# Spreading router weights by 32-row matmuls of 392 columns in two row groups

## The diff under test

The transposes that make combT are twice as many and half as wide: each turns two tiles (64 columns) into 64 rows, so that the 392 tokens of one chunk and half share one group of 32 rows. A spread becomes one matmul of 32 rows and 392 columns; the two halves lie in neighbouring row groups and are issued one after the other, once both products of the pair before are done. The second bias becomes one 32-row matmul for each half. The places of `first`, `second` and the work between shift accordingly, and the router's logits are put in the order of tiles that the new layout wants.

```diff
--- before.py
+++ after.py
@@ -58,6 +58,7 @@
 HEADS, DH = 4, 32
 HID = HEADS * DH
 E, FF = 8, 64
+SR = 4 * E
 KC = 2.0 ** 14
 NP = E // 2
 XS = 2.0 ** 6
@@ -182,7 +183,7 @@
         w1_16 = sb("w1_16", [P, 2, NP, 2 * FF], F16)
         b2_hi = sb("b2_hi", [P, C])
         b2_h16 = sb("b2_h16", [P, C], F16)
-        b2_16 = sb("b2_16", [P, NQ, C], F16)
+        b2_16 = sb("b2_16", [P, C], F16)
 
 
         xf = [sb(f"xf{i}", [P, HW]) for i in range(2)]
@@ -754,10 +755,7 @@
                 prep(v.tensor_scalar(b2_hi[:], b2_hi[:], b2part_sb[:, 0:1], None, ALU.mult))
                 prep(v.scalar_tensor_tensor(out=b2_32, in0=b2_32, scalar=b2part_sb[:, 1:2], in1=b2_hi[:],
                                             op0=ALU.mult, op1=ALU.add))
-                prep(v.memset(b2_16[:], 0.0))
-                for q in range(NQ):
-                    rows = slice(q * 4 * E, (q + 1) * 4 * E)
-                    prep(v.tensor_copy(b2_16[rows, q, :], b2_32[rows, :]))
+                prep(v.tensor_copy(b2_16[:], b2_32))
 
                 v.memset(mark[:], 0.0).then_inc(w_ready, 1)
 
@@ -929,10 +927,10 @@
                 for h in range(2):
 
                     dve.wait_ge(r_mm, a.n * 2 + h + 1)
-                    t = slice(h * NT // 2, (h + 1) * NT // 2)
+                    low, full = (x[:].rearrange("p (j h) e -> p h j e", h=2)[:, h] for x in (lgl, lg))
                     ps = pt[h][0:TL, 0:NT // 2 * 2 * E].rearrange("p (t k) -> p t k", k=2 * E)
-                    step(v.tensor_copy(lgl[:, t, :], ps[:, :, E:2 * E]))
-                    step(v.tensor_tensor(lg[:, t, :], ps[:, :, 0:E], lgl[:, t, :], ALU.add))
+                    step(v.tensor_copy(low, ps[:, :, E:2 * E]))
+                    step(v.tensor_tensor(full, ps[:, :, 0:E], low, ALU.add))
                 step(v.tensor_reduce(m1, lg[:], AX.X, ALU.max))
                 step(v.tensor_tensor(oh1[:], lg[:], bc(m1, E), ALU.is_equal))
                 step(v.tensor_tensor(oh1[:], oh1[:], order, ALU.mult))
@@ -1254,10 +1252,17 @@
                 pe.wait_ge(comb_done, m.n + 1)
                 flat = comb[:].rearrange("p t k e -> p (t k e)")
                 dst = py[:, 0:CK].bitcast(F16)
-                for n in range(2 * NCK):
-                    last = nc.tensor.transpose(dst[:, n * TL:(n + 1) * TL], flat[:, n * P:(n + 1) * P],
+                for n in range(NCK * NQ):
+                    rows = slice(n // (2 * NQ) * 2 * SR, (n // (2 * NQ) + 1) * 2 * SR)
+                    col = n % (2 * NQ) * TL
+                    last = nc.tensor.transpose(dst[rows, col:col + TL], flat[:, n * 2 * SR:(n + 1) * 2 * SR],
                                                ident16[0:TL, 0:TL])
                 last.then_inc(ct_t, 1)
+
+            def share_rows(ck, h):
+
+                g = ck // 2 * 2 + h
+                return slice(g * SR, (g + 1) * SR)
 
             def second(m, ck, p):
 
@@ -1271,10 +1276,10 @@
                         o = h * HALF + ck * CK
                         mm(out_y[h][:, 0:CK], tokid[:], split2[m.par][:, o:o + CK], start=True, stop=False,
                            skip_group_check=True)
-                    for q in range(NQ):
-                        for h in range(2):
-                            mm(out_y[h][:, q * TL:(q + 1) * TL], b2_16[:, q, :],
-                               combT[m.par][:, h, ck * TL:(ck + 1) * TL], start=False, stop=False, skip_group_check=True)
+                    for h in range(2):
+                        rows = share_rows(ck, h)
+                        mm(out_y[h][:, 0:CK], b2_16[rows, :], combT[m.par][rows, ck % 2, :], start=False, stop=False,
+                           skip_group_check=True)
 
                 pe.wait_ge(hg_ready, (m.n * NCK + ck) * 2 * NP + 2 * p + 2)
                 for h in range(2):
@@ -1298,30 +1303,41 @@
                                   start=(part == 0), stop=(part == 1))
                     last.then_inc(h_mm, 1)
 
-                for j in range(2 * NP):
+                def spread(p):
+                    if ck > 0 or p > 0:
+
+                        pe.wait_ge(hg_ready, (m.n * NCK + ck) * 2 * NP + 2 * p)
+                    if ck == 0 and p == 0:
+
+                        pe.wait_ge(ct_done, m.n + 1)
+                    for h in range(2):
+                        rows = share_rows(ck, h)
+                        mm(pw[h][:, 0:CK], sel_sb[rows, ck // 2 * 2 + h, p, :], combT[m.par][rows, ck % 2, :], start=True, stop=True
+                           ).then_inc(b_mm, 1)
+
+                def beside(j):
                     if j in between:
                         between[j]()
+
+                for p in range(NP):
+                    beside(2 * p)
                     if m is None:
+                        beside(2 * p + 1)
                         continue
-                    p, h = j // 2, j % 2
-                    if j < 2:
-                        first(j)
-                    if 1 <= j < 2 * NP - 1:
-                        first(j + 1)
-                    if ck > 0 or j >= 2:
-
-                        pe.wait_ge(hg_ready, (m.n * NCK + ck) * 2 * NP + j - 1)
-                    if ck == 0 and j == 0:
-
-                        pe.wait_ge(ct_done, m.n + 1)
-                    for q in range(NQ):
-                        last = mm(pw[h][:, q * TL:(q + 1) * TL], sel_sb[:, q, p, :],
-                                  combT[m.par][:, h, ck * TL:(ck + 1) * TL], start=True, stop=True)
-                    last.then_inc(b_mm, 1)
-                    if h == 1 and p > 0:
+                    if p == 0:
+                        first(0)
+                        beside(1)
+                        first(1)
+                    spread(p)
+                    if p < NP - 1:
+                        first(2 * p + 2)
+                    if p > 0:
+                        beside(2 * p + 1)
                         second(m, ck, p - 1)
-                    elif h == 1 and before is not None:
+                    elif before is not None:
                         second(m, before, NP - 1)
+                    if p < NP - 1:
+                        first(2 * p + 3)
 
             def finish(m, ck):
                 if m is not None:
```

## The computation

```python
logits = tokens @ router_w.T
probs = softmax(logits)
rw, re = top_k(probs, 2); rw = rw / rw.sum(-1)
combine = zeros((N, 8)).at[arange(N)[:, None], re].set(rw)
out = tokens
for e in range(8):
    h = gelu(tokens @ w1[e] + b1[e])
    y = h @ w2[e] + b2[e]
    out = out + combine[:, e:e + 1] * y
```

## Baseline

| | before |
|---|---|
| median of 3 runs | 786.51 us (785.83 to 787.56) |
| profiled execution | 786.21 us, span 784.4 us |
| TensorE (PE) busy | 663.3 us, 85%, 7032 matmul records |
| weight load (PEld) busy | 405.9 us, 52% |
| VectorE (DVE) busy | 500.4 us, 64% |
| ScalarE (ACT) busy | 422.3 us, 54% |
| GpSimd (POOL) busy | 242.9 us, 31% |
| chain that ended last | PE 59%, DVE 16%, ACT 13%, issue 4%, POOL 4% |
| mean granted TensorE clock | 0.944 of full speed |

### Profiler output for the unedited kernel

The page is one execution under the profiler, slowest core; times in us unless marked ns, Lnnn a source line. Parts: engine busy times, 40 slices in busy tenths (PEclk is TensorE's granted clock), DMA queues, the critical chain, the costliest instruction groups (busy, mean ns, idle before and its releaser), DMA issues.

```text
span 784.4 us, 17364 instructions
## 1 busy us (share of the span) xinstructions
PE 663.3 (85%) x7032; PEld 405.9 (52%) x7032; DVE 500.4 (64%) x1178; ACT 422.3 (54%) x761; POOL 242.9 (31%) x382
## 2 busy tenths in 40 slices
PE   0666797799889997899889997999889988994795
PEld 0444565465556565556556555656546555553342
DVE  6655346775678567866677576865777567355653
ACT  1233463665476656565566546566556547554442
POOL 1133433332350524243252325152343235122000
PEclk9985699899999999999999999999999999996698
DMA  6450205020501214120510232120511000100011
GB/s 180 89 127 1 45 6 126 1 41 6 120 11 43 44 37 96 42 45 3 130 29 15 46 78 53 42 46 7 125 42 29 18 7 2 42 2 1 15 28 41
DMA packets 6511, 36.48 MB, mean 47 GB/s; under 512 B 1248, under 2 KB 1824, under 8 KB 5536
## 3 DMA queue, kind: packets, MB, share of 16 engines
q1 hardware_dynamic: 5152, 28.96, 16.6%
q0 software_dynamic: 1280, 6.42, 3.5%
HBM read 21.19 MB, written 6.42 MB: 35 GB/s over the span
## 4 chain that ended last, share of the span: by engine, by line
PE 59%; DVE 16%; ACT 13%; issue 4%; POOL 4%; DMA 2%; SPq 0%; DVEq 0%; ACTq 0%; POOLq 0%
PE pz L1297 9%; PE py L1281 6%; PE pc L1281 5%; PE pt L1156 5%; PE pc L1110 4%; PE pc L1144 4%; PE pt L1071 4%; ACT split L565 4%; ACT hid L607 3%; PE pb L1207 2%; PE pc L1318 2%; ACT L607 2%; PE pt L1247 2%; PE pb L1318 2%; DVE ss L830 2%
## 5 line engine op out<-in xcount | busy, mean ns | idle before, releaser
L607 ACT ACTIVATE hid<-pz 128x392 f32<-128x392 f32 x256 | 122.7, 503 | 71.4 <-PE pz L1297 69.1
L1297 PE MATMUL pz<-split,w 128*128 128x392 f16 x512 | 129.7, 340 | 23.2 <-ACT hid L607 14.7
L457 POOL TENSOR_TENSOR split_tok<-xln,split_tok 98x512 f16<-98x512 f32 x64 | 78.3, 1249 | 125.1 <-ACT split_tok L556 125.1
L980 DVE TENSOR_TENSOR hg<-pb,hid 128x392 f32<-128x392 f32 x128 | 72.1, 564 | 41.2 <-PE pb L1318 25.0
L980 DVE TENSOR_TENSOR hg<-pc,hid 128x392 f32<-128x392 f32 x128 | 71.9, 561 | 36.0 <-ACT hid L607 23.7
L438 POOL TENSOR_TENSOR xp<-xf,xp 64x784 f16<-64x784 f32 x30 | 48.1, 1634 | 146.2 <-ACT xp L514 146.2
L1297 PEld LDWEIGHTS pz<-split,w 128*128 128x128 f16 x512 | 35.6, 99 | 86.6 <-ACT hid L607 53.0
L575 ACT ACTIVATE expk<-pt 98x512 f32<-98x512 f32 x64 | 37.4, 596 | 54.8 <-PE pt L1156 54.8
L450 POOL TENSOR_TENSOR res<-res,cg 128x392 f32<-128x392 f32 x32 | 31.5, 1016 | 110.5 <-DVE cg L920 110.5
L1281 PE MATMUL pc<-hg,all 128*64 128x392 f32 x256 | 56.7, 522 | 9.0 <-DVE hg L980 9.0
L835 DVE TENSOR_TENSOR xln<-xc,root 98x504 f32<-98x504 f32 x64 | 48.8, 798 | 18.9 <-POOL root L477 18.6
(11 more groups left out here) (213 smaller groups left out, 1236.8 us busy)
## 6 DMA issues: line engine op xcount, KB each, us to landing
xf<-in_x SPq DMA_DIRECT2D x14, 784.0 KB, 8.2
res<-in_x SPq DMA_DIRECT2D x16, 392.0 KB, 11.4
out_y<-t POOLq DMA_DIRECT2D x16, 392.0 KB, 4.3
xs<-xp SPq DMA_DIRECT2D x8, 420.5 KB, 3.9
xs<-xp SPq DMA_DIRECT2D x8, 413.2 KB, 5.4
zsh<-zt SPq DMA_DIRECT2D x72, 12.7 KB
all<-in_pack SPq DMA_DIRECT2D x1, 907.5 KB, 10.0
xf<-in_x SPq DMA_DIRECT2D x2, 448.0 KB, 6.1
```

Source lines behind the costliest of these rows:

```text
L457: g.tensor_tensor(split_tok[:, t, C:P], xln[:, t, :], split_tok[:, t, 0:C], ALU.subtract).then_inc(done, 1)
L607: s.activation(hid[j % 4][:], pz[j % 2][:, 0:CK], ACT.Gelu, scale=1.0 / (TS * WS)).then_inc(h_act, 1)
L980: v.tensor_tensor(hg[j % 4][:], pw[j % 2][:, 0:CK], hid[j % 4][:], ALU.mult).then_inc(hg_ready, 1)
L1297: last = mm(pz[h][:, 0:CK], w1_16[:, part, p, :], split2[m.par][:, o:o + CK], start=(part == 0), stop=(part == 1))
```

## Forecast, written ahead of the run

The prediction took TensorE's own order of work as the bound, busy 85% of the span. Its terms (-22, +11, +12, +6, up to +3, -3, +3 us) were summed to about +10 us, forecast 794 us, range 775 to 804.

## Timing with the edit

The edit cost 5.2% of the run time.

The changed kernel takes 827.56 us (827.31 to 829.09) beside 787.03 us for the kernel before on the same chip: a ratio of 1.0517, 95% interval 1.0494 to 1.0540. It is 40.5 us slower; 794 us had been forecast, with 804 us as the upper end of the range.

A forecast was written before the change was run, and what follows sets the result against it.

The forecast's parts named there:

- the term for these waits: Spreads wait for both products of the pair before; VectorE loses about 0.4 us a few times an image: +3 us.
- The prices of the form: Around each spread pair: 0.35 to about 0.18 us (-22 us), about 0.09 us to enter (+11), 0.12 to leave (+12).
- net +7 us for form, bias, transposes and neighbours: Spread pairs -22, +11 and +12 us; second bias +6; transposes up to +3; attention's output matmuls beside second layer -3.
- The rival on the other side: Small groups' weights load behind running matmuls, shape changes cost nothing: 770 to 775 us; faster was given 0.33.

## Looking back

### Why the prediction was wrong

The main cause is the order that came with the pairing of the halves. With the old 128-row matmuls and only the new order the kernel took 819.70 us beside 785.94 us, +34 us; the whole change costs 5.2%, the order alone 4.4%. The new order makes TensorE wait for the other engines, most of all in the fourth chunk, where 3.65 of 5.55 us an image are lost and the clock falls behind the waits.

- The prediction counted TensorE's own time, on the ground that it is busy 85% of the span and waits little. That is a mean over stretches with different limits. In the kernel before, TensorE was busy for 18.18 of 18.52 us (98%) in chunks 2 and 3, but for 9.49 of 11.91 us (80%) from the convolution's end to the router transposes, where chunk 4 lies, and for 15.03 of 17.49 us (86%) in the stretch behind it with chunk 1. The row of chunk 4 (us from the start, length; busy time of PE, PEld, DVE, ACT and POOL; granted clock, DMA share, GB/s):

```profile
384.97:396.88 11.91, 9.49 (x89) 6.81 (x89) 7.79 (x17) 9.70 (x19) 6.59 (x16) 1.00 0.36 77
```

- In chunk 4 the old order kept spreads ahead of VectorE, and the change took that lead away: a spread of either half now waits for both products of the pair before. The first pair must also wait for the bank of the last convolution chunk, and so stands behind sixteen centring matmuls (they subtract the mean over the channels), which the kernel puts ahead of that wait. What TensorE waits for after a change can't be read from its waits before it.
- The step that failed is the term for these waits, put at 0.4 us a few times an image, +3 us in all. The new order alone costs 5.1 us an image (91.35 against 86.23 us a step), +34 us: eleven times as much.
- In that term the largest part is chunk 4, from the convolution's end to the router transposes: 11.91 us before, 15.56 after. Before, TensorE stood there 1.13 us for a hidden unit and not at all for VectorE's product; now it stands 0.93 us for the hidden unit and 1.27 us for the product, and right after that its granted clock drops to about half. The sixteen centring matmuls behind it take 3.43 us instead of 1.95. An image of the same run that kept the full clock took 13.93 us. With the wait filled by repeated matmuls that compute nothing new it was 13.94 us, and with the centring moved into it 12.60 us (811.01 us for the kernel). So of 3.65 us, 1.6 are the clock, 1.3 more are idle time that useful work fills, and 0.7 us are left.
- The rest of the loss is about 1.0 us in chunks 2 and 3 and 0.9 us in chunk 1 of each image. With the old matmuls in the new order they are 1.2 and 0.6 us, so these too are mostly order. By the profile's waits TensorE stands longer for other engines there: 0.8 us against 0.2 in chunks 2 and 3, mostly for hidden units, and 3.0 against 2.1 in the stretch with chunk 1. What each of the moved pieces (`first` behind `second`, the pair behind the second product) contributes was not separated, and the cause stays open to that extent.
- The prices of the form held. A pair of 32-row matmuls starts within 10 ns. Two full matmuls of 392 columns, 0.34 us in a stretch of equal shapes, hold TensorE 0.43 us when the pair follows, so entering costs 0.09 us; the pair holds it 0.27 us until the next full matmul, 0.10 us more than the 0.17 us of its columns. The weight loads of the spreads and of their follower start only with their matmuls (at 357.94 and 358.21 us in the kernel after). So the prediction's net +7 us for form, bias, transposes and neighbours was about right: the whole change costs 40.5 us and its order alone 33.8, so about 7 us are left for these terms. In a steady image they come to 0.4 us (91.78 against 91.35 us), which is about 3 us over eight images; where the rest lies was not traced.
- That the kernel would be slower was forecast and came out, but the forecast's slowdown was mostly this form, and the measured one is mostly the waits. The sum also has two slips. Its terms give +10 us, which on the 786.51 us before is 796.5 and not 794 us; and 0.4 us a few times in each of eight images is more than 3 us (three times would be 10 us). Neither accounts for the miss.
- The Trainium skill, page "TensorE: Matmul & The Clock Gate", section "Part 3: Packing small matmuls — row/col tiling", says that matmuls in different 32-row groups run at the same time. The trace agrees: the two starts are 0 to 10 ns apart.
- The section "HAM oscillation — how this bites in real kernels" of the same page of the Trainium skill describes a kernel whose bursts of matmuls run at the lower clock because DMA waits of 3 to 5 us stand between them. The trace agrees that waits throw the clock back, but here shorter ones did it: 0.93 and 1.27 us, in a stretch of 3.5 us in which TensorE was busy for 1.32 us, with a granted clock of 0.53 right after. One of six steady images kept its clock after the same two waits; the runs do not show why.
- The rival on the other side, shape changes that cost nothing and 770 to 775 us, did not come about. In the old order the 32-row form, half by half, took 814.07 us beside 787.63, still +26 us. So the order is not the only cost: where the halves do not run side by side, every spread pays for its own changes of shape.

### What to carry to other kernels

When two operations are joined so that they can run side by side, write down what each waited for alone, and what the joined pair waits for: the later of all inputs and the later of all banks, and in program order everything queued behind it waits too. Price that by the stretch in which the other engines are the limit, not by the mean waits of the profile. Where an in-order engine must wait, put independent work in front of the wait; here the move of sixteen matmuls ahead of one wait was worth 2% of the kernel.

### What the hardware showed

- Half clock after a wait made untouched work slow: sixteen float32 matmuls took 3.43 us at a granted 0.53 and 1.91 us at full clock, in the same order of instructions and after the same two waits of 0.93 and 1.27 us. Whether the clock falls thus differs between images of one run: it fell there in five of six steady images. Adding matmuls that computed nothing new raised the kernel's speed by 1% (818.95 us against 827.56).
- A change of tile rows between 128 and 32 costs about 0.1 us each way (0.09 us into a pair of spreads, 0.10 us out of it); going from 128 to 64 tile columns cost as much (0.27 us for four old spreads ahead of the second layer, 0.18 us ahead of a full matmul). For the second bias in the kernel after this shows as steps of 0.28 us (into) and 0.29 us (out) where 0.19 and 0.17 us stood before (356.13, 356.41 and 356.70 us in the kernel after; 341.76, 341.95 and 342.12 us before).
